# Making the fused GRU weights of layers two to five inside the first group, and loading ScalarE's table with its first instruction

## The edit

Ahead of step 0 only the first layer's fused matrix is made. In group 0 step k (k = 0 to 3) makes that of layer k + 1: TensorE's matmul stands behind the step's z gate and ahead of the next aggregation, ScalarE's copy behind the step's other work and ahead of the copy of an expert piece, VectorE's subtraction behind the new state h and ahead of the step's second batch of extra work. All five use one PSUM bank, so each matmul waits for the low half before it; the transposed weights move to buffers that stay untouched meanwhile. The first aggregation is issued before the second graph's transposes, and its edges are made earlier. ScalarE's first instruction becomes a one-column sigmoid that needs only a constant, so that its function table is loaded then.

```diff
--- before.py
+++ after.py
@@ -164,20 +164,21 @@
         Y_RING = len(y_room) // 2
         y0, y1 = y_room[0::2], y_room[1::2]
         final = [adj_raw[1][:, q, :].rearrange("p (c d) -> p c d", c=C) for q in range(RING)]
+        table = sb("table", [P, 1])
         norm3 = [sb(f"norm3{q}", [P, C, 2]) for q in range(RING)]
 
         weight_raw = [r_sb[:, l * D:(l + 1) * D] for l in range(4)] + [z_sb[:, 0:D]]
-        weightT = [n_sb[:, l * D:(l + 1) * D] for l in range(4)] + [z_sb[:, D:2 * D]]
+        weightT_all = w2_parts[:, E * FC - 4:E * FC, :, :].rearrange("p c i d -> p (c i d)").bitcast(FP32)
+        weightT = [weightT_all[:, l * D:(l + 1) * D] for l in range(L)]
         w_ih_raw = t_sb[:, 0:3 * D].rearrange("p (g e) -> p g e", g=3)
         w_hh_raw = xfT[:, 0:3 * D].rearrange("p (g e) -> p g e", g=3)
-        w_ihT = d_sb[:, 0:3 * D]
+        w_ihT = xfT[:, 0:3 * D]
         raw = [payload[0][:, :, :, :].rearrange("p c k r -> p (c k r)")[:, 0:1024],
                payload[1][:, :, :, :].rearrange("p c k r -> p (c k r)")[:, 0:1024]]
 
         bank = [ctx.enter_context(nc.psum_tensor(f"bank{i}", [P, 512], FP32)) for i in range(8)]
         ps_agg, ps_r, ps_z, ps_in, ps_hn, ps_t, ps_prep, ps_post = bank
         w2_flat = w2_parts[:, :, :, :].rearrange("p c i d -> p (c i d)")
-        fused_bank = [ps_t, ps_in, ps_post, ps_r, ps_z]
         ps_y = bank[0:RING]
         ps_up, ps_hid, ps_down, ps_xs = bank[0:2], bank[2:4], bank[4:6], bank[6]
 
@@ -584,7 +585,8 @@
             last.then_inc(w_transposed, 1)
 
             def fuse(l):
-                pe.matmul(fused_bank[l][:, 0:3 * D], lhsT=weightT[l], rhs=w_ihT, start=True, stop=True).then_inc(w_fused, 1)
+                pe.wait_ge(w_lo_ready, l + 1)
+                pe.matmul(ps_post[:, 0:3 * D], lhsT=weightT[l], rhs=w_ihT, start=True, stop=True).then_inc(w_fused, 1)
 
             def aggregate(st, g, s):
 
@@ -651,6 +653,8 @@
                 l = k // S
                 previous = before(g, k, first, last)
                 pe.wait_ge(agg_lo_ready, st + 1)
+                if first and k % S == 0:
+                    pe.wait_ge(w_lo_ready, l + 2)
                 mm3(ps_r[:, :], w_fused_hi[:, l, R], w_fused_lo[:, l, R], agg_hi[:, :], agg_lo[:, :], False, True).then_inc(r_done, 1)
                 pe.wait_ge(pre_n_ready, st)
                 pe.matmul(ps_in[:, :], lhsT=w_fused_hi[:, l, NN], rhs=agg_lo[:, :], start=True, stop=False)
@@ -669,6 +673,8 @@
                 pe.matmul(ps_in[:, :], lhsT=w_fused_lo[:, l, NN], rhs=agg_hi[:, :], start=False, stop=False)
                 pe.matmul(ps_in[:, :], lhsT=w_fused_hi[:, l, NN], rhs=agg_hi[:, :], start=False, stop=True).then_inc(in_done, 1)
                 mm3(ps_z[:, :], w_fused_hi[:, l, Z], w_fused_lo[:, l, Z], agg_hi[:, :], agg_lo[:, :], False, True).then_inc(z_done, 1)
+                if first and k + 1 < L:
+                    fuse(k + 1)
                 if not first and k in POST_COUNT:
                     count(g - 1, POST_COUNT[k])
                 if not first and k in POST_GATE:
@@ -689,16 +695,14 @@
                     hidden_gates(st + 1, (k + 1) % S)
 
             transpose_prepared(0, 0)
-            pe.wait_ge(w_copied, 4)
-            for l in range(2):
-                fuse(l)
+            pe.wait_ge(w_copied, 2)
+            fuse(0)
+            pe.wait_ge(edges_ready[0], 1)
+            pe.wait_ge(bias_ready, 1)
+            aggregate(0, 0, 0)
             pe.wait_ge(h_hi_ready, 1)
             transpose_prepared(0, 1)
-            for l in range(2, L):
-                fuse(l)
-            pe.wait_ge(edges_ready[0], 1)
-            aggregate(0, 0, 0)
-            pe.wait_ge(w_lo_ready, L + 1)
+            pe.wait_ge(w_copied, 4)
             hidden_gates(0, 0)
 
             groups(pe, step)
@@ -811,7 +815,11 @@
             act.dma_start(rows[3:6, :], b_hh.rearrange("(g f) -> g f", f=D)).then_inc(loaded_rows, 16)
             act.dma_start(rows[6:6 + B * C, :], nodemask.rearrange("b (c p) -> (b c) p", p=P)).then_inc(loaded_rows, 16)
 
-            def prepared(g, s, i):
+            def fused_hi(l):
+                act.wait_ge(w_fused, l + 1)
+                copy(w_fused_hi[:, l, :], ps_post[:, 0:3 * D]).then_inc(w_hi_ready, 1)
+
+            def prepared(g, s):
 
                 act.wait_ge(xn_ready, post_index(g, s) + 1)
                 copy(ht_hi[s], xn[s][:, :, :]).then_inc(ht_hi_ready, 1)
@@ -866,7 +874,7 @@
                         copy(ht_hi[ps], ps_t[:, :].rearrange("p (c d) -> p c d", c=C)).then_inc(ht_hi_ready, 1)
                         copy(h_hi[ps], h[ps][:, :]).then_inc(h_hi_ready, 1)
                     elif followed:
-                        prepared(pg + 1, ps, pst + 2)
+                        prepared(pg + 1, ps)
                 act.wait_ge(z_done, st + 1)
                 act.wait_ge(zd_ready, st * 2)
                 act.activation(z_sb[:, :], ps_z[:, :], ACT.Sigmoid, bias=bias_rz[:, 1:2]).then_inc(z_ready, 1)
@@ -884,24 +892,25 @@
                     post_norm(g - 1, POST_NORM[k])
                 if not last and k in PREP_NORM:
                     prep_norm(g + 1, PREP_NORM[k])
+                if first and k + 1 < L:
+                    fused_hi(k + 1)
                 if first and k < LOADS:
                     act.wait_ge(loaded_raw[k % 2], (k // 2 + 1) * 16)
                     copy(expert_parts(k)[0], raw_piece(k)).then_inc(expert_hi_ready, 1)
 
 
+            act.wait_ge(consts_set, 4)
+            act.activation(table[:, :], exponent[:, 0:1], ACT.Sigmoid)
             act.wait_ge(loaded_x0, 16)
             prep_norm(0, 0)
             act.wait_ge(w_transposed, 2)
             copy(w_hh_hi[:, :], ps_hn[:, 0:3 * D]).then_inc(w_hi_ready, 1)
+            prepared(0, 0)
+            fused_hi(0)
             prep_norm(0, 1)
-            prepared(0, 0, 0)
-            for l in range(L):
-                act.wait_ge(w_fused, l + 1)
-                copy(w_fused_hi[:, l, :], fused_bank[l][:, 0:3 * D]).then_inc(w_hi_ready, 1)
-                if l == 1:
-                    prepared(0, 1, 1)
             act.wait_ge(bias_ready, 1)
             split_agg(0)
+            prepared(0, 1)
             groups(act, step)
             place_biases(act, b1_parts, 0, F)
             post_norm(G - 1, 0)
@@ -1129,6 +1138,10 @@
 
             PARTS = ("logits", "chosen", "places", "slots")
 
+            def fused_lo(l):
+                v.wait_ge(w_hi_ready, l + 2)
+                v.tensor_tensor(w_fused_lo[:, l, :], ps_post[:, 0:3 * D], w_fused_hi[:, l, :].bitcast(FP32), ALU.subtract).then_inc(w_lo_ready, 1)
+
             def step(g, k, first, last):
                 st = g * ST + k
                 s = k % S
@@ -1163,6 +1176,8 @@
                 for i, half in enumerate(halves_of):
                     v.wait_ge(zd_ready, st * 2 + i + 1)
                     v.tensor_tensor(h[s][:, half], n_sb[:, half], d_sb[:, half], ALU.add).then_inc(h_ready, 1)
+                if first and k + 1 < L:
+                    fused_lo(k + 1)
                 extras(g, k, "b", first, last)
 
             v.wait_ge(loaded_x0, 16)
@@ -1174,21 +1189,18 @@
             v.tensor_copy(cols[:, :], ps_agg[:, 0:2 * 3 + B * C]).then_inc(bias_ready, 1)
             v.wait_ge(w_transposed, 2)
             v.tensor_copy(w_ihT, ps_in[:, 0:3 * D]).then_inc(w_copied, 1)
-            v.tensor_copy(n_sb[:, :], ps_r[:, :]).then_inc(w_copied, 1)
+            v.tensor_copy(weightT_all[:, 0:4 * D], ps_r[:, :]).then_inc(w_copied, 1)
+            v.wait_ge(loaded_adj[0], 16)
+            make_edges(0, 0, slice(0, C)).then_inc(edges_ready[0], 1)
+            prepared(0, 0, 0)
             v.tensor_copy(weightT[4], ps_z[:, 0:D]).then_inc(w_copied, 1)
             v.wait_ge(bias_ready, 1)
             v.tensor_tensor(bias_rz[:, :], cols[:, 0:2], cols[:, 3:5], ALU.add).then_inc(w_copied, 1)
             v.wait_ge(w_hi_ready, 1)
             v.tensor_tensor(w_hh_lo[:, :], ps_hn[:, 0:3 * D], w_hh_hi[:, :].bitcast(FP32), ALU.subtract).then_inc(w_lo_ready, 1)
-            v.wait_ge(loaded_adj[0], 16)
-            make_edges(0, 0, slice(0, C)).then_inc(edges_ready[0], 1)
-            prepared(0, 0, 0)
-            for l in range(L):
-                v.wait_ge(w_hi_ready, l + 2)
-                v.tensor_tensor(w_fused_lo[:, l, :], fused_bank[l][:, 0:3 * D], w_fused_hi[:, l, :].bitcast(FP32), ALU.subtract).then_inc(w_lo_ready, 1)
-                if l == 1:
-                    prepared(0, 1, 1)
+            fused_lo(0)
             split_agg(0)
+            prepared(0, 1, 1)
             v.wait_ge(loaded_adj[1], 16)
             make_edges(0, 1, slice(0, C)).then_inc(edges_ready[1], 1)
             groups(v, step)
```

## What the kernel has to compute

```python
def _L0_gnn_ref(x, adj, mask, weight, w_ih, w_hh, b_ih, b_hh):
    ...
    A = (adj != 0).astype(x.dtype)
    h = x
    for l in range(weight.shape[0]):                 # 5 layers
        m = jnp.einsum('bnd,de->bne', h, weight[l])
        agg = jnp.einsum('bij,bid->bjd', A, m)
        h = _gru_cell(agg, h, w_ih, w_hh, b_ih, b_hh)
    return h * mask[..., None]
...
x = x + _L0_gnn_ref(_layernorm(x, axis=-1), adj, nodemask, ...)
x = x + _L0_ffn_ref(_layernorm(x, axis=-1), ...)
```

## Where the time went without the edit

| what | value |
|---|---|
| median of three runs | 872.12 us (871.17 to 874.76) |
| the profiled execution | 871.1 us, span 869.4 us |
| TensorE matmul busy | 803.8 us (92% of the span) |
| VectorE busy | 724.8 us (83%) |
| ScalarE busy | 522.1 us (60%) |
| GpSimd busy | 493.3 us (57%) |
| chain that ended last, by engine | PE 78%, DVE 8%, POOL 4%, SPq 4%, ACT 2%, DMA 2%, issue 2% |

### One profiled run, no edit

How to read it: one execution, slowest core, us unless ns; L and a number is a source line. 1 busy time by engine, 2 the same in 40 slices (tenths; PEclk the granted TensorE clock), 3 DMA queues, 4 the chain that set the end, 5 groups by cost and what they waited for, 6 DMA issues and landing times.

```text
span 869.4 us, 15868 instructions
## 1 busy us (share of the span) xinstructions
PE 803.8 (92%) x4610; PEld 670.2 (77%) x4610; DVE 724.8 (83%) x2301; ACT 522.1 (60%) x1032; POOL 493.3 (57%) x499
## 2 busy tenths in 40 slices
PE   6999999999999999999999999949989999997662
PEld 4777887887887888888788788739989999997220
DVE  5789989989989989998998998976876888876376
ACT  5776775776686675786677576625443555543154
POOL 3365328427535634733842842752777777777376
PEclk9999999999999999999999999979999999999697
DMA  9524101301300300210210100113344333331783
GB/s 296 137 74 170 49 1 42 106 1 35 113 1 26 122 1 20 80 49 13 80 55 1 43 8 1 38 42 74 89 111 118 100 106 105 94 87 36 230 250 100
DMA packets 77215, 67.40 MB, mean 78 GB/s; under 512 B 8834, under 2 KB 63022, under 8 KB 77133
## 3 DMA queue, kind: packets, MB, share of 16 engines
q1 hardware_dynamic: 68272, 49.39, 20.1%
q0 software_dynamic: 8704, 16.93, 5.5%
q10 hardware_dynamic: 156, 0.07, 0.0%
HBM read 44.07 MB, written 23.28 MB: 77 GB/s over the span
## 4 chain that ended last, share of the span: by engine, by line
PE 78%; DVE 8%; POOL 4%; SPq 4%; issue 2%; ACT 2%; DMA 2%; POOLq 0%; DVEq 0%
PE bank L567 10%; PE bank L569 10%; PE bank L568 10%; PE bank L597 8%; PE bank L594 8%; PE bank L786 4%; PE bank L614 4%; PE bank L750 3%; PE bank L738 2%; PE bank L669 2%; PE bank L656 2%; PE bank L670 2%; SPq L347 2%; PE bank L741 2%; PE bank L739 2%
## 5 line engine op out<-in xcount | busy, mean ns | idle before, releaser
L462 POOL TENSOR_TENSOR halves<-h,halves 128x512 fp32r<-128x512 f32 x80 | 103.6, 1295 | 194.7 <-ACT halves L808 193.9
L477 POOL DMA_INDIRECT dispatched<-payload,slots x128 | 131.1, 1024 | 34.2 <-issue 34.1
L860 ACT ACTIVATE r_sb<-bank,bias_rz 128x512 f32<-128x512 f32 x80 | 54.7, 684 | 112.3 <-PE bank L569 112.3
L916 ACT ACTIVATE adj_raw<-bank 128x512 f32<-128x512 f32 x72 | 43.0, 598 | 105.0 <-PE bank L741 103.7
L808 ACT ACTIVATE halves<-bank 128x256 fp32r<-128x256 f32 (+1 forms) x188 | 93.0, 516 | 7.0 <-PE bank L758 6.5
L567 PE MATMUL bank<-halves,w_hh_hi 128*128 128x512 f32 x240 | 95.2, 397 | 1.4 <-POOL halves L462 1.4
L569 PE MATMUL bank<-halves,w_hh_hi 128*128 128x512 f32 x240 | 95.1, 396 | 0.0
L568 PE MATMUL bank<-halves,w_hh_lo 128*128 128x512 f32 x240 | 94.9, 395 | 0.0
L455 POOL TENSOR_TENSOR norm<-norm,exponent 128x4 f32<-128x4 f32 x48 | 61.4, 1279 | 50.1 <-DVE norm L966 28.2
L594 PE MATMUL bank<-edges_all,halves 128*128 128x512 f32 x320 | 89.6, 402 | 0.0
L876 ACT ACTIVATE n_sb<-t_sb,cols 128x256 f32<-128x256 f32 x160 | 72.6, 501 | 25.0 <-DVE t_sb L1152 24.5
(11 more groups left out here) (217 smaller groups left out, 2335.9 us busy)
## 6 DMA issues: line engine op xcount, KB each, us to landing
adj_raw<-in_adj SPq DMA_DIRECT2D x16, 1024.0 KB, 5.4
adj_raw<-dispatched SPq DMA_DIRECT2D x120, 65.0 KB
payload<-in_L_ffn_w SPq DMA_DIRECT2D x8, 512.0 KB, 4.0
edges_all<-result SPq DMA_DIRECT2D x16, 256.0 KB, 4.4
out_x<-adj_raw SPq DMA_DIRECT2D x16, 256.0 KB, 2.3
dispatched<-payload,slots POOLq DMA_INDIRECT x128
adj_raw<-result SPq DMA_DIRECT2D x8, 256.0 KB, 4.0
payload<-result SPq DMA_DIRECT2D x8, 256.0 KB, 4.5
```

The costliest lines, as they stand in the source:

```text
L462: pool.tensor_tensor(h_lo[s], h[s][:, :], h_hi[s].bitcast(FP32), ALU.subtract).then_inc(h_lo_ready, 1)
L477: pool.indirect_dma_start(out=dispatched[:, :], out_offset=bass.IndirectOffsetOnAxis(ap=slots[s][:, n:n + 1], axis=0), in_=payload[s][:, n ...
```

## Expected

The constants' fixed landing was taken to bound step 1, then TensorE's wait for GpSimd's halves, released about 0.5 us later by step 2's low half: 872.12 + 0.0 + 0.5 = 872.6 us, range 870.2 to 874.6.

## On the chip

The edit hardly moved the run time (+0.35%).

The changed kernel took 876.12 us (median, 874.68 to 877.19); the kernel before, timed beside it, 873.43 us (870.63 to 875.78). The ratio is 1.0035, interval 1.0026 to 1.0044: a small loss, clear of noise.

What follows compares the result with a forecast made beforehand.

Steps and rivals of the forecast that it cites:

- the matmuls are hidden: Steps 1 to 3 of group 0: step 1's matmul falls into VectorE's wait, those of steps 2 and 3 into TensorE's; cost 0.
- The early start: Ahead of step 0: without four fused matrices (about 2.0 us) and the table load (1.28 us), it starts some 3.3 us earlier.
- The hold by the constants: Step 1: VectorE waits for beta, landed at 30.38 us, so an earlier step 0 only lengthens this wait; gain 0.
- The transfers do not change: SyncE's queue: only the transfers ahead set when beta lands, 30.38 us, and the change leaves them as they are.

## Review

### Why the prediction was wrong

The change was forecast at 872.6 us, no change; it takes 876.12 us, 0.35% more than the kernel before, which took 873.43 us in the same comparison (the forecast had started from 872.12).

**The main cause is TensorE's work inside the steps.** Without any wait for the constants in step 1, the four steps of group 0 in which the change makes a fused matrix took 29.23 us in the changed kernel and 27.29 in the kernel before: 1.94 us more, as 0.65, 0.62, 0.56 and 0.11. With the changed kernel's four fused matrices left out (every layer used the first one's), steps 0, 2 and 3 went back to the lengths before (6.03, 6.48 and 8.24 us, against 6.67, 7.09 and 8.35 with them), and the kernel took 874.0 us, a ratio of 1.0010 (0.9998 to 1.0022) to the kernel before instead of 1.0035 (1.0026 to 1.0044).

**The step that failed: "the matmuls are hidden".** The forecast let only one subtraction count, 0.5 us in step 2; it hid step 1's matmul in VectorE's wait for the constants and those of steps 2 and 3 in TensorE's wait for GpSimd, and step 0's it did not count. But each step's aggregation stands behind the matmul on TensorE, and where TensorE is the chain, the step becomes longer by the matmul: the chain of the changed kernel names it at 0.65 us in steps 0, 1 and 2, and without the wait for the constants steps 0 and 1 grew by 0.65 and 0.62 us. That is most of what was missed. For steps 2 and 3 together the forecast was nearly right, 0.67 us for 0.5 (0.72 in the traces of the result): step 3's matmul was hidden but for 0.11 us (the wait for GpSimd shrank from 1.41 to 0.98 us), the subtraction is on the chain at 0.47 us as forecast, and the rest fits step 2's matmul, since VectorE now waits for the aggregation behind it.

**The early start did not come.** Step 0 was to start 3.3 us earlier; its first sigmoid started 1.10 us later (23.34 against 22.24 us). Counted from the landing of W_hh, which varies between executions, it came after 16.25 us instead of 14.82, and in two more traces with the same front after 14.82 and 14.92: no gain. The first fused matmul waits for a semaphore count whose first increment is the low half of W_hh, which VectorE now makes behind the edges; 1.06 us of that delay is one subtraction that took 1.75 us instead of 0.69. TensorE stood idle for 3.95 us, the granted clock fell to 0.50 and the first aggregation ran at 1.2 GHz. With this one wait moved the sigmoid came 11.18 us after the landing, 3.6 us earlier than before (at 19.07 us): the estimate's size was about right, the dependence had been overlooked. Of its terms only the table load was measured apart, 1.33 us for 1.28.

**The hold by the constants was right, its price of 0 was not.** The forecast said that VectorE's wait in step 1 takes whatever is gained ahead of it. It does: with the fused matmul's wait moved, VectorE stood idle for 5.03 us until beta, the last of the constants, had landed. But such a wait also stops TensorE, and then the clock falls: after 3.90 us of idle time it was granted a mean of 0.57 over 34 to 38 us, and this kernel took 878.51 us, more than the changed one. The table load alone, a gain of 1.68 us at step 0, made the kernel before slower, 1.0034 (1.0021 to 1.0047): in its trace step 2 came 3.16 us later, 1.61 of it by a later landing of beta and 1.55 on the way from there, with matmuls at half clock from 34.1 to 37.4 us. With the wait for the constants moved out of step 1 as well as the fused matmul's, the early start reached the end: 871.01 us, ratio 0.9969 (0.9957 to 0.9982), where the moved wait alone took the kernel before to 872.38 us, 0.9990 (0.9976 to 1.0003). The Trainium skill, "TensorE: Matmul & The Clock Gate", section "HAM oscillation — how this bites in real kernels", describes waits for DMA between bursts of matmuls that throw the clock back; these traces agree, with idle stretches of 2.88, 3.52 and 3.90 us ahead of the fall in step 1, while the 1.41 us of idle time in step 3 of the kernel before left the clock at 1.00.

**"The transfers do not change" was not borne out.** The last constant was taken to land at 30.4 us whatever the change does. In the three traces with the kernel before's front it took 3.2 or 3.3 us from its issue, in all six with the early table load 4.6 to 5.5 us, and VectorE was released at 32.07 to 32.69 us where it waited. What makes it later isn't shown. It is not why the change loses: with the wait for the constants moved out of the way in both, the changed kernel took 875.94 us and the kernel before 872.38 us, and in the traces the wait made step 1 only 0.02 us longer in the changed kernel (7.12 against 7.10 us), whose TensorE was busy meanwhile.

**What stays open.** The work in the steps accounts for about 2 us of a loss of 2.7 us (medians) to 3.1 us (ratio), and of 3.6 us where the constants' wait is moved in both kernels. The remainder is not settled. It lies within what varies between executions: the half clock in the front (step 0 at 14.8 to 16.3 us after the landing of W_hh with the changed front, 14.8 to 15.1 with the old one), that landing itself (7.0 to 9.3 us), the hold, and the end of the program (300.4 to 303.7 us behind the last step). Another 0.25 us came in the first step of group 1. Three of the four traces with the work in the steps show it, the one with the fused matmul's wait alone moved does not, and neither does the kernel without that work; it was not traced to an instruction.

### What to carry to other kernels

Before work is moved from a start-up into a loop, ask which engine's chain it joins there: a matmul that stands ahead of the next step's first matmul costs up to its full length wherever TensorE is the chain, however idle the other engines are (here 0.65, 0.62 and 0.56 us in three steps, and 0.11 in the fourth, where TensorE had to wait anyway). Where a shared bank or a counting semaphore replaces several separate ones, check that the first wait on it doesn't also count something that is now made later. And before a start is made earlier, find the wait that ends last behind it: if a load holds it, move that wait first, since the time gained can come back as idle time of TensorE and then as half clock.

### What the runs showed of the hardware

- With the table load moved to ScalarE's first instruction and nothing else changed, a gain of 1.68 us at the start became a loss of 3.16 us two steps later. About half of it was a later landing of the last constant; the rest came behind idle time of 3.52 us on TensorE, with matmuls of 0.63 us instead of 0.40 until the clock was back.
- In three executions with the front of the kernel before, the load of W_hh released TensorE at 7.42, 8.05 and 9.32 us, and the start of step 0 moved with it (22.24, 22.86 and 24.39 us).
- The same 64 KB load took 3.2 to 5.5 us from issue to landing. In the changed kernel and in the kernel before:

```profile
beta_sb<-in_L_ffn_beta SPq DMA_DIRECT2D x1, 64.0 KB, 4.8
```

```profile
beta_sb<-in_L_ffn_beta SPq DMA_DIRECT2D x1, 64.0 KB, 3.2
```

- In the changed kernel's front a VectorE subtraction with two inputs in SBUF took 1.75 us instead of 0.69, since GpSimd's had started just before it:

```profile
11.83 1.31 POOL L463 TENSOR_TENSOR halves<-h,halves 128x512 fp32r<-128x512 f32 x1 [2.50 <-ACT halves L812]
11.94 1.75 DVE L993 TENSOR_TENSOR halves<-xn,halves 128x512 fp32r<-128x512 f32 x1
```

In the changed kernel with the constants' wait moved, VectorE's came first (11.86 us, 0.69 us) and GpSimd's, 0.20 us behind it, took 1.60 us. The Trainium skill, "SBUF — State Buffer", section "SBUF: two separate sides", says that the two share a pair of ports as an exclusive lock for a whole instruction; both traces agree with it.
